# Edge counts in 16 bits summed by VectorE, paced weight pieces, and an own buffer beside three bias rows in a graph-network kernel

**Profile.** The page is one execution under the profiler, slowest core; times in us unless marked ns, Lnnn a source line. Parts: engine busy times, 40 slices in busy tenths (PEclk is TensorE's granted clock), DMA queues, the critical chain, the costliest instruction groups (busy, mean ns, idle before and its releaser), DMA issues.

```text
span 1158.8 us, 20920 instructions
## 1 busy us (share of the span) xinstructions
PE 1077.9 (93%) x6808; PEld 991.0 (86%) x6808; DVE 782.8 (68%) x1512; ACT 568.0 (49%) x1007; POOL 714.3 (62%) x982
## 2 busy tenths in 40 slices
PE   6889899889999999999999999999999999998597
PEld 6778787669989899889998899987999879998595
DVE  7898866646765667755676656666778857878524
ACT  7777765535522256123561235524576637666140
POOL 4553492746557665575755856489656867488662
PEclk9999999889999999999999999999999999999799
DMA  5100002230202302122021210222101100020101
GB/s 124 29 7 1 1 1 73 76 125 19 82 1 84 98 6 82 38 55 93 5 79 46 80 49 31 85 102 73 64 1 43 68 17 30 2 78 33 37 1 45
DMA packets 40305, 56.92 MB, mean 49 GB/s; under 512 B 13779, under 2 KB 14029, under 8 KB 40077
## 3 DMA queue, kind: packets, MB, share of 16 engines
q1 hardware_dynamic: 40202, 55.58, 15.0%
HBM read 51.44 MB, written 4.12 MB: 48 GB/s over the span
## 4 chain that ended last, share of the span: by engine, by line
PE 77%; DVE 9%; POOL 5%; issue 3%; ACT 2%; DMA 2%; DVEq 0%; POOLq 0%; SPq 0%; ACTq 0%; PEldq 0%
PE ps L338 43%; PE ps L1710 8%; PE ps L360 7%; PE ps L745 4%; PE ps L1998 3%; PE ps L2017 3%; DVE oh_d L640 2%; PE ps L2180 2%; PE ps L1684 1%; DVE oh_s L643 1%; PE ps L1964 1%; PE ps L1194 1%; PE ps L1207 1%; POOL w_lo L378 1%; DMA x<-x 1%
## 5 line engine op out<-in xcount | busy, mean ns | idle before, releaser
L378 POOL TENSOR_TENSOR w_lo<-w_raw,w_hi 128x512 fp32r<-128x512 f32 x152 | 203.5, 1339 | 12.7
L338 PE MATMUL ps<-yt_hi,w_hi 128*128 128x314 f32 x640 | 201.3, 315 | 3.9 <-DVE yt_lo L2082 3.8
L338 PE MATMUL ps<-yt_hi,w_lo 128*128 128x314 f32 x640 | 197.4, 308 | 0.0
L338 PE MATMUL ps<-yt_lo,w_hi 128*128 128x314 f32 x640 | 197.1, 308 | 0.0
L457 POOL TENSOR_SCALAR prob<-prob,rinv 125x628 f32<-125x628 f32 x160 | 126.2, 791 | 104.8 <-DVE rinv L442 85.9
L401 ACT ACTIVATE pt_hi<-ps 125x625 fp32r<-125x625 f32 x160 | 109.2, 694 | 103.7 <-PE ps L360 102.5
L375 POOL TENSOR_SCALAR w_hi<-w_raw 128x512 fp32r<-128x512 f32 x152 | 96.0, 632 | 72.1 <-DMA w_raw<-L_gnn_wo 38.5
L745 PE MATMUL ps<-oh_s,oh_d 125*125 125x314 bf16 x800 | 117.1, 303 | 23.6 <-DVE oh_s L643 17.7
L745 PEld LDWEIGHTS ps<-oh_s,oh_d 125*125 125x125 bf16 x800 | 105.5, 138 | 34.9 <-DVE oh_s L643 22.9
L338 PEld LDWEIGHTS ps<-yt_hi,w_hi 128*128 128x128 f32 x640 | 121.5, 190 | 5.9 <-issue 2.8
L338 PEld LDWEIGHTS ps<-yt_lo,w_hi 128*128 128x128 f32 x640 | 121.3, 190 | 0.2
(11 more groups left out here) (300 smaller groups left out, 2821.9 us busy)
## 6 DMA issues: line engine op xcount, KB each, us to landing
w_raw<-L_gnn_m_w SPq DMA_DIRECT2D x8, 1024.0 KB, 5.4
w_raw<-L_gnn_W SPq DMA_DIRECT2D x6, 1024.0 KB, 5.4
w_raw<-L_gnn_wv SPq DMA_DIRECT2D x4, 1024.0 KB, 6.5
w_raw<-L_gnn_wq SPq DMA_DIRECT2D x4, 1024.0 KB, 5.4
w_raw<-L_gnn_wk SPq DMA_DIRECT2D x4, 1024.0 KB, 7.5
w_raw<-L_gnn_wo SPq DMA_DIRECT2D x4, 1024.0 KB, 6.1
w_raw<-L_gnn_Wv SPq DMA_DIRECT2D x2, 1024.0 KB, 5.5
w_raw<-L_gnn_Wq SPq DMA_DIRECT2D x2, 1024.0 KB, 5.5
```

The lines of the kernel that those rows point to most:

```text
L338: ins = pe.matmul(out_ap, lhs(i, kk), rhs(j, kk), start=kk == 0 and n == 0, stop=kk == count - 1 and n == 2)
L378: pool.tensor_tensor(w[slot][1][:, kk, 0:cols], w_raw[slot][:, kk, 0:cols], w[slot][0][:, kk, 0:cols].bitcast(FP32), ALU.subtract).then_in ...
```

**Starting point.**

- time, median of 3 runs: 1162.89 us (1161.98 to 1163.72)
- the profiled execution: its time, span: 1160.6 us, 1158.8 us
- busy over the span: TensorE 1077.9 us, VectorE 782.8, GpSimd 714.3, ScalarE 568.0
- 30 to 60 us: TensorE busy 25.13 of 30 us, VectorE 26.32
- 60 to 90 us: TensorE 25.21, VectorE 29.66
- 90 to 120 us: TensorE 27.39, VectorE 24.69
- 210 to 240 us: TensorE 21.52, granted clock 0.83
- GpSimd in 0 to 145 us: 25 adds of high counts 20.5 us, 20 of low counts 17.3 us, 8 weight pieces 16.4 us (5.3 + 11.1), memset of `cnt` 2.7 us
- VectorE, one add of 125 x 314 counts: 0.713 us in the mean of 5 (at 138 to 143 us)
- VectorE, low half of `h`, L673: 5 subtractions, 0.679 us in the mean, within chunk 1
- masks done (L1079): 213.26 us
- weights of k: issued at 225.61 us, landed 10.6 us later
- VectorE from 230.72 to 238.17 us: no instruction

**Task.**

```python
edge_index = jnp.stack([src, dst])
h = jnp.maximum(_layernorm(x, axis=-1), 0.0)
x = x + _L0_gnn_ref(h, edge_index, ...)   # segment_sum(h[src], dst) + h, then two products
h = jnp.maximum(_layernorm(x, axis=-1), 0.0)
x = x + _L1_gnn_ref(h, edge_index, ...)   # two products, segment_sum
h = jnp.maximum(_layernorm(x, axis=-1), 0.0)
x = x + _L2_gnn_ref(h, edge_index, node_vec1, ...)  # 4 blocks of attention (4 heads) and MLP
h = jnp.maximum(_layernorm(x, axis=-1), 0.0)
x = x + _L3_gnn_ref(h, edge_index, ...)   # 2 layers of attention (8 heads), norm and MLP
return x
```

**Modification.** The sums of the counts, `below` and `above` become 16-bit integers in memory of their own; VectorE adds a chunk's five tiles in two wide operations, in the middle of the next chunk, and adds the identity with the first chunk. Only the last chunk's high counts (32 bits) are still added by GpSimd. GpSimd splits a weight piece each 14 edge tiles. The low half of `h` is made after the last one-hots. In the entry, `gt` gets memory of its own, the three rows are loaded as soon as the masks are done, ahead of the spill of x, and the four order tables are new. The diff is cut; of the tables two are shown.

```diff
@@ -22,7 +22,7 @@
 from concourse import mybir
 
 FP32, F32R = mybir.dt.float32, mybir.dt.float32r
-BF16, FP16, I32 = mybir.dt.bfloat16, mybir.dt.float16, mybir.dt.int32
+BF16, FP16, I32, I16 = mybir.dt.bfloat16, mybir.dt.float16, mybir.dt.int32, mybir.dt.int16
 ALU = mybir.AluOpType
 ACT = mybir.ActivationFunctionType
 
@@ -114,25 +114,25 @@
 
 
 ENTRY_PE = """
-- b0.0 b1.0 b2.0 b0.1 b1.1 b2.1 b3 b4 g0.0 g1.0 g0.1 g2.0 g1.1 g2.1 c1 g3.0 g3.1 f0.0 f0.1 f1.0 f1.1 f2.0 f2.1
-f3.0 c2 f3.1 o0.0 o1.0 o0.1 o1.1 o2.0 o2.1 o3.0 o3.1 o4.0 o4.1 y0 y1 y2 y3 y4 rA rB tA tB ga.0 ga.1 ga.2 m0 p0
-m1 p1 m2 m3 p2 p3 n1_0 p4 a1_0 m4 n1_1 n1_2 v0 a1_1 n1_3 a1_2 n1_4 v1 a1_3 v2 a1_4 v3 v4
+- b0.0 b1.0 b2.0 b0.1 b1.1 b2.1 b3 b4 g0.0 g0.1 g1.0 g2.0 g3.0 c1 g1.1 g2.1 g3.1 f0.0 f1.0 f0.1 f1.1 f2.0 f2.1
+c2 f3.0 f3.1 o0.0 o1.0 o0.1 o1.1 o2.0 o2.1 o3.0 o3.1 o4.0 o4.1 y0 y1 y2 y3 y4 rA rB tA tB ga.0 ga.1 ga.2 m0 p0
+p1 m1 m2 p2 m3 m4 p3 n1_0 p4 n1_1 a1_0 n1_2 a1_1 n1_3 v0 a1_2 v1 n1_4 a1_3 v2 a1_4 v3 v4
 """.split()
...
 ENTRY_POOL = """
-ai0 dg0 w1 dg1 xb0 xb1 xb2 dg2 ai1 ai2 wsp xb3 ai3 ai4 xb4 dg3 dg4 rd:o0 rn rd:o1 rd:o2 rd:o3 rd:o4 wv0 wv1 wq0
-wv2 wv3 wq1 yp rd:p0 rd:p1 rd2:0 rd:p2 rd2:1 rd:p3 rd2:2 rd:p4 rd2:3 wq2 rd2:4 wk0 wk1 wq3 wk2 wk3
+xb0 ai0 w1 dg0 rn ai1 xb1 xb2 dg1 dg2 ai2 xb3 ai3 ai4 dg3 xb4 wsp rd:o0 rd:o1 rd:o2 rd:o3 dg4 rd:o4 yp wv0 wv1
+wv2 wq0 wq1 wv3 wq2 rd:p0 rd:p1 rd:p2 rd2:0 rd2:1 rd:p3 rd2:2 rd:p4 rd2:3 rd2:4 wk0 wk1 wk2 wq3 wk3
 """.split()
 LOOP_PE = """
 q0.0 q0.1 k1.0 k0.0 k0.1 k1.1 q1.0 s0_0 s0_1 s0_2 - q1.1 s0_3 q2.0 s0_4 t0_0 s1_0 - t0_1 q2.1 s1_1 t0_2 - k2.0
@@ -473,14 +473,16 @@
     OH = 8
     oh_d = sb("oh_d", "qk", [R, OH, W], BF16, 1280)
     oh_s = sb("oh_s", "qk", [R, OH, H2], BF16, 1280 + OH * W * 2)
-    HALF = TILES * H2 * 4 + 8
     OHA = (1, 3, 5, 7)
     nsrcm = sb("nsrcm", "rows", [R, ET], FP32, 4480)
     nsrcv = sb("nsrcv", "rows", [R, ET], FP32, 5120)
     away = sb("away", "qk", [R, len(OHA), H2], BF16, 1280 + OH * W * 2 + OH * H2 * 2)
     offset = sb("offset", "pt", [R, 1])
-    above = sb("above", "ot", [R, TILES, H2], I32)
-    below = sb("below", "ot", [R, TILES, H2], FP32, HALF)
+    above = sb("above", "ot", [R, TILES, H2], I16)
+    below = sb("below", "ot", [R, TILES, H2], I16, 3200)
+    sums = sb("sums", "ot", [R, TILES, W], I16, 6400)
+    diagonal_ones = sb("diagonal_ones", "ot", [R, R], I16, 12800)
+    above_last = sb("above_last", "ot", [R, TILES, H2], I32, 13056)
     h_pair = pair("h", "yt", [R, TILES, D])
     bi = pair("bi", "pt", [R, TILES, W])
     b2row = sb("b2row", "cond", [R, D])
@@ -512,7 +514,7 @@
     s_cf = sem("counts_filled")
     s_last, s_fa, s_fd = sem("last_counts_added"), sem("counts_above_as_floats"), sem("counts_below_ready")
     s_above, s_below = sem("counts_above"), sem("counts_below")
-    s_added, s_zero = sem("counts_added"), sem("counts_set")
+    s_added, s_ident = sem("counts_added"), sem("identity_made")
     s_st0, s_rs0, s_hn0, s_hh, s_hl = sem("a_stats"), sem("a_rstd"), sem("a_norm"), sem("a_hhi"), sem("a_hlo")
     s_k, s_fw, s_row1, s_wl1 = sem("constants_and_pads"), sem("c_weights_ready"), sem("b2row_loaded"), sem("l1_w_loaded")
     s_noise, s_wszero, s_wsz = sem("c_noise_loaded"), sem("ws_zeroed"), sem("ws_constant_rows")
@@ -558,7 +560,6 @@
         pool.iota(node[:], [[1, W]], base=0, channel_multiplier=0,
                   allow_small_or_imprecise_dtypes=True).then_inc(s_node, 1)
         steps.done(pool.memset(ident[:], 0.0))
-        steps.done(pool.memset(cnt[:], 0.0))
         steps.wait(pool)
         steps.done(pool.affine_select(out=ident[:], in_=ident[:], compare_op=ALU.not_equal, fill=1.0, base=0,
                                       pattern=[[-1, 128]], channel_multiplier=1))
@@ -568,27 +569,7 @@
         steps.done(pool.memset(one[:], 1.0))
         steps.done(pool.memset(far[:], -NOEDGE))
         steps.wait(pool)
-        for m in range(TILES):
-            first, last = m * R, (m + 1) * R
-            middle = min(max(first, H2), last)
-            if middle > first:
-                pool.tensor_copy(cnt[:, m, first:middle], ident[0:R, 0:middle - first]).then_inc(s_zero, 1)
-            if middle < last:
-                pool.tensor_copy(cnt_i[:, m, middle:last], ident[0:R, middle - first:R]).then_inc(s_zero, 1)
-
-        def add(c):
-
-            for m in range(TILES):
-                n = c * TILES + m
-                before = (s_zero, TILES + 1) if c == 0 else (s_added, 2 * (n - TILES) + 2)
-                pool.wait_ge(*before)
-                if c < CHUNKS - 1:
-                    pool.wait_ge(s_below, n + 1)
-                    pool.tensor_tensor(cnt[:, m, 0:H2], cnt[:, m, 0:H2], below[:, m, :],
-                                       ALU.add).then_inc(s_added, 1)
-                pool.wait_ge(s_above, n + 1)
-                pool.tensor_tensor(cnt_i[:, m, H2:W], cnt_i[:, m, H2:W], above[:, m, :],
-                                   ALU.add).then_inc(s_added if c < CHUNKS - 1 else s_last, 1)
+        pool.sem_inc(s_ident, 1)
 
         for t in range(TILES):
             pool.wait_ge(s_st0, t + 1)
@@ -608,15 +589,17 @@
         pool.memset(mask[:, :, N:W], 0.0).then_inc(s_k, 1)
         for part in bi:
             pool.memset(part[:, :, N:W].bitcast(FP32), 0.0).then_inc(s_k, 1)
-        for c in range(CHUNKS):
-            add(c)
-            if c < 2:
-                pool.wait_ge(s_wl[c], 16)
-                split_weights(pool, steps, c, s_ws0[c])
-            if c == 2:
-                pool.wait_ge(s_hl, TILES)
-                pool.memset(act1[:], 1.0).then_inc(s_k, 1)
-                pool.memset(noise[:, N:W], 0.0).then_inc(s_k, 1)
+        for n in range(2 * C):
+            pool.wait_ge(s_ohu, 40 + 14 * n)
+            pool.wait_ge(s_wl[n // C], 16)
+            split_weights(pool, steps, n // C, s_ws0[n // C], [n % C])
+        pool.wait_ge(s_added, CHUNKS - 1)
+        for m in range(TILES):
+            pool.wait_ge(s_above, (CHUNKS - 1) * TILES + m + 1)
+            pool.tensor_tensor(cnt_i[:, m, H2:W], cnt_i[:, m, H2:W], above_last[:, m, :], ALU.add).then_inc(s_last, 1)
+        pool.wait_ge(s_hl, TILES)
+        pool.memset(act1[:], 1.0).then_inc(s_k, 1)
+        pool.memset(noise[:, N:W], 0.0).then_inc(s_k, 1)
 
     def count_dve(dve):
         steps = Steps(s_va)
@@ -647,10 +630,28 @@
 
             n = c * TILES + m
             dve.wait_ge(s_above, n + 1)
-            if c > 0:
-                dve.wait_ge(s_added, 2 * (n - TILES) + 2)
-            dve.scalar_tensor_tensor(out=below[:, m, :], in0=above[:, m, :], scalar=-PACK, in1=bank(n % 8),
-                                     op0=ALU.mult, op1=ALU.add).then_inc(s_below, 1)
+            high, lower = (sums[:, m, H2:W], sums[:, m, 0:H2]) if c == 0 else (above[:, m, :], below[:, m, :])
+            if c == CHUNKS - 1:
+                high = above_last[:, m, :]
+            dve.scalar_tensor_tensor(out=lower, in0=high, scalar=-PACK, in1=bank(n % 8), op0=ALU.mult,
+                                     op1=ALU.add).then_inc(s_below, 1)
+
+        def add(c):
+
+            dve.wait_ge(s_below, (c + 1) * TILES)
+            if c == 0:
+                dve.wait_ge(s_ident, 1)
+                steps.done(dve.tensor_copy(diagonal_ones[:], ident[0:R, 0:R]))
+                steps.wait(dve)
+                for m in range(TILES):
+                    here = sums[:, m, t_slice(m)]
+                    ins = dve.tensor_tensor(here, here, diagonal_ones[:], ALU.add)
+            else:
+                dve.wait_ge(s_added, c)
+                steps.done(dve.tensor_tensor(sums[:, :, 0:H2], sums[:, :, 0:H2], below[:], ALU.add))
+                total = cnt_i[:, :, H2:W] if c == CHUNKS - 2 else sums[:, :, H2:W]
+                ins = dve.tensor_tensor(total, sums[:, :, H2:W], above[:], ALU.add)
+            ins.then_inc(s_added, 1)
 
         for c in range(CHUNKS):
             for o in range(OH):
@@ -664,20 +665,22 @@
                     if o == OH - TILES:
                         dve.wait_ge(s_x0, 16)
                     dve_stats(dve, steps, o + TILES - OH, x[:, o + TILES - OH, :], s_st0)
+            if c > 0:
+                add(c - 1)
             with dve.Fori(2, CT // OH) as j:
                 for o in range(OH):
                     onehots(j * OH + (c * CT + o), o, False)
-            if c == 1:
-                for t in range(TILES):
-                    dve.wait_ge(s_hh, t + 1)
-                    dve.tensor_tensor(h_pair[1][:, t, :], res[:, t, :], h_pair[0][:, t, :].bitcast(FP32),
-                                      ALU.subtract).then_inc(s_hl, 1)
+        for t in range(TILES):
+            dve.wait_ge(s_hh, t + 1)
+            dve.tensor_tensor(h_pair[1][:, t, :], res[:, t, :], h_pair[0][:, t, :].bitcast(FP32),
+                              ALU.subtract).then_inc(s_hl, 1)
+        dve.wait_ge(s_added, CHUNKS - 1)
         for m in range(TILES + 1):
             if m < TILES:
                 unpack(CHUNKS - 1, m)
```

(45 more changed lines are left out.)

**Predicted.** TensorE was taken as the floor in counting, with VectorE slowed beside GpSimd's adds, and the late bias row as holding the entry. 1162.9 - 8 + 1.5 - 5 - 0.5 = 1150.9, taken as 1150.5 us; range 1144 to 1157 us.

**Outcome.** The edit saved 1.8% of the run time.

The changed kernel takes 1141.64 us (1141.23 to 1141.73, 4 runs) against 1163.14 us of the runs beside it (median of 4): 0.982 of the time, 95% interval 0.9804 to 0.9836, or 21.5 us less. The profiled execution took 1141.23 us, its span is 1139.4 us, with TensorE busy for 1072.8 us, VectorE 773.4, GpSimd 682.8.

What follows compares the result with a forecast made beforehand.

Steps and rivals of the forecast that it cites:

- the loss left over in a chunk: Edge counting: 2.5 us of loss assumed to stay in each chunk after the change, against 7.6, 4.8 and 2.7 us before.
- the floor: Edge counting: TensorE bounds a chunk, whose 160 matmuls at 0.137 us each need 21.9 us.
- 5 + 2 + 0.5: Edge counting: us to be gained in the three middle chunks, in order, part of 8 us in all.
- the subtractions for h: End of counting: five subtractions of 0.68 us each, now just before the last unpacking, cost about 1.5 us.
- the 0.5 forecast for it: Last chunk of edge counting: 0.5 us gained, the last term of the 8 us.
- The rows: Entry: bias rows loaded once masks are done, about 213 us, gain 5 us of up to 7.
- the weights of k: Entry: still landing after about 236 us and split on GpSimd, they give back some of the rows' up to 7 us.
- The tables: Entry: the new order tables gain 0.5 us.
- The other side: Counting: a wide add takes as long as five narrow ones, eight take 28.5 us, half delaying TensorE: about 1165 us; slower 0.04.

**Why the forecast had the sign and the cause right and the size too small.**

**What made the kernel faster.** Two thirds of the gain is edge counting (13.9 of 21.3 us by the traces), and the main cause is that VectorE no longer makes one-hots while GpSimd works on tables in the same memory. With nothing but GpSimd's 40 adds left out of the old kernel, its time fell from 1162.3 to 1151.6 us, and counting by 9.5 us. The other 4.4 us of counting lie between that kernel and the changed one, where mainly the weight pieces differ, one at a time in place of four in a row: set in two bursts again in the changed kernel, they cost 4.3 us by the medians (6.8 us of counting in the profiled execution, the slowest of its four). With both put back (adds whose result nobody reads, and bursts) the changed kernel took 1163.6 us, as long as before; that it meets the old time so closely is in part chance, since VectorE's own wide adds, new in the change, run into GpSimd's work there.

It is the engines running beside each other that costs, not a chain of waits through GpSimd: in counting the old trace has no wait of VectorE or ScalarE for GpSimd, the adds put back alone had nobody waiting for them and still cost 18 us, and the old kernel without its adds, the signals kept, gained 10.7 us. A pair of one-hots takes 0.66 us with GpSimd quiet, 1.15 to 1.86 beside adds or a split. The Trainium skill, "SBUF — State Buffer", section "Who interferes with whom", says that the two engines share a pair of ports, which one instruction holds to its end, and that `tensor_scalar` in a two-port mode is among those that want it. By that rule a one-hot in such a mode would wait for the GpSimd instruction under way, 0.8 us in the case of an add; the trace agrees as far as a pair loses 0.5 to 1.2 us, but no run here looked at the ports themselves or at the mode.

**The step that failed: the loss left over in a chunk.** The forecast read the floor from the trace (160 matmuls, 21.9 us) and then left 2.5 us of loss in each chunk on top, a number that no row gave. Measured are 22.43 us in each of the three middle chunks, with 154 matmuls at 0.135 us and one wait of 0.5 us for the second unpacked bank: 22.43 - 160 x 0.135 = 0.8 us. The old trace had it: wherever GpSimd was quiet, TensorE ran 110 matmuls without a gap. So the middle chunks gave 13.5 us where 7.5 were forecast (5 + 2 + 0.5). This is some 6 of the 9 us by which the forecast missed; the rest is the subtractions for h (1.5 us) and the entry, 7.3 us where 5.5 were counted. The last chunk gave 0.4, and the 0.5 forecast for it came from the same guess, so that hit is luck: there TensorE waits 1.0 us for ScalarE's one-hots, for which it didn't wait in the old kernel, and, as before, 2.1 us for the last counts.

**The subtractions for h.** The forecast took 1.5 us off the gain, since the five subtractions stand just before the last unpacking now. With them back in the second chunk counting ended at 129.25 us instead of 128.81, so no such loss is there; the time of that kernel, 1140.2 us, lies 1.4 us below the change's, but in the stretches behind counting, and the intervals of their ratios overlap. The term was about 1.5 us too much. (Counted from the kernel before beside each, that kernel gained 21.9 us and the change 21.5.)

**The rows.** The forecast saw rightly that the bias row, queued behind the spill and the weights of k, held the chain, and counted 5 of at most 7 us, the rest given back by the weights of k. Loaded late again in the changed kernel, the rows cost 3.7 us (1145.3 us), and VectorE's wait for the row was back with 6.12 us. The weights of k cost no wait: in the changed kernel they land 11.8 us after their issue at 210.4 us, and GpSimd, which comes to them at 222.39 us, splits them with no wait that the trace shows. But the split does give something back, in another way: it now runs beside VectorE's subtractions for the low half of V, which the old kernel did with GpSimd quiet, in 0.68 us each. The first row is of the kernel before, the others of the changed one, where both stand in the chain of waits:

```profile
247.24 0.68 DVE L1518 TENSOR_TENSOR v_lo<-vtmp,v_hi 125x512 fp32r<-125x512 f32 x1
```

```profile
227.37 1.48 DVE L1527 TENSOR_TENSOR v_lo<-vtmp,v_hi 125x512 fp32r<-125x512 f32 x1
...
229.60 1.68 DVE L1527 TENSOR_TENSOR v_lo<-vtmp,v_hi 125x512 fp32r<-125x512 f32 x1
```

With the old tables and only the rows early these subtractions are as slow (1.19 to 1.66 us), but the chain doesn't go through them, and the stretch from the second residual (x with the second small layer added) to the transposes in the first attention block fell from 85.15 to 78.06 us, 7.1 us, the full 7.46 us of VectorE's old wait but for 0.4.

**The tables.** The new order tables were counted as 0.5 us, and no more is to be seen while the rows are early: 151.72 us of entry with the old ones, 151.52 with the new ones (150.57 in the kernel with the subtractions for h moved back), and a time that was 2.6 us lower with the old ones (1139.0 us). With the rows late, the changed kernel, and so mainly its new tables, shortens the stretch before the transposes from 85.15 to 82.15 us: they hide part of the same wait. The two gains overlap, they don't add: 7.1 and 3.0 us alone, 7.7 together.

**The other side.** The forecast's strongest way to a slower kernel, that a wide add costs VectorE as much as five narrow ones (3.6 us), is refuted: 0.96 us each, 1.78 with the 32-bit output, and in the middle chunks the ring had the slack for them. In the last chunk the 32-bit one runs beside a weight piece, the chain goes through the one-hot behind it, and TensorE waits 0.2 us. Even with GpSimd's adds and weight pieces put back one took 2.04 us at most.

**Behind counting, the clock.** From the end of counting to the first residual (x with the first small layer added) the profiled execution took 1.86 us longer than before, from there to the second residual 1.54 us less, and neither is of the change's making: the changed kernel with only the rows loaded late, which runs the same program up to that load, took 54.80 and 18.31 us for them, against 57.16 and 16.87 in the change and 55.30 and 18.41 before. What differs is TensorE's granted clock. In the change it is 0.50 and 0.56, near the lower of its two levels, 1.2 GHz, after a stretch with 2.90 of 5 us busy (each line: stretch, length, busy us of PE, PEld, DVE, ACT, POOL, granted clock, DMA share, GB/s):

```profile
126.00:131.00 5.00, 2.90 (x21) 2.44 (x20) 4.28 (x6) 2.51 (x7) 3.94 (x6) 0.92 0.01 2
131.00:136.00 5.00, 3.26 (x15) 3.00 (x15) 2.96 (x4) 4.01 (x7) 4.75 (x7) 0.50 0.00 0
136.00:141.00 5.00, 5.00 (x23) 5.00 (x22) 4.42 (x7) 1.46 (x3) 0.31 (x1) 0.56 0.02 3
```

With the rows late:

```profile
131.00:136.00 5.00, 3.26 (x21) 3.00 (x20) 2.97 (x5) 4.36 (x8) 4.75 (x7) 0.82 0.00 0
136.00:141.00 5.00, 5.00 (x35) 4.87 (x34) 4.83 (x8) 2.35 (x4) 0.26 (x1) 1.00 0.01 3
```

Between 136 and 141 us TensorE does 23 matmuls in one and 35 in the other. In the next stretch it is the other way round, the change at full clock from 191 us on and the kernel before at 0.71 in the same place:

```profile
191.00:196.00 5.00, 4.69 (x28) 3.38 (x26) 0.73 (x2) 4.02 (x8) 4.83 (x6) 1.00 0.00 0
```

```profile
203.00:208.00 5.00, 5.00 (x22) 3.19 (x21) 3.07 (x3) 3.49 (x5) 4.83 (x5) 0.71 0.00 0
```

Why the clock came back later in one of two equal stretches stays open, and a microsecond or two of each comparison hangs on it.

**What to carry to other kernels.**

When two engines run together and one of them slows down, price it from the trace by the same instruction with the other engine quiet, and take the floor that those quiet stretches show as what you get back, with no extra loss put on by feel; then look whether another engine is late next, as ScalarE was in the last chunk. Work off the critical path is not free if it slows the engine that is on it: spread it in pieces small enough for the buffer between (one piece each 14 tiles cost nearly nothing, four in a row 2 us or more), or give it to the slowed engine itself in one wide operation. And two cures for the same wait don't add (7.1 and 3.0 us alone, 7.7 together): give the sum the larger one only. A difference of a microsecond or two between two profiled executions need not come from the change: compare the stretch with another kernel that runs the same instructions there, and read the granted clock beside it.

**What the runs showed of the hardware that was not expected.**

- One instruction that sums 1570 16-bit counts of 125 partitions takes 0.96 us on VectorE; a narrow add of 314 counts with a 32-bit float input and output took 0.71 us in the mean beside GpSimd's. With 16-bit inputs and a 32-bit output the wide one takes 1.78 us, also with GpSimd idle.
- GpSimd loses as well: beside that 1.78 us add the first half of a weight piece took 2.51 us, against 0.62 to 1.04 us in the seven pieces before it in the changed kernel.
- A stretch in which TensorE waits for one-hots can cost twice: in the kernel with the adds put back, after 6 us with 2.97 us busy, its granted clock was 0.51 for the next 6 us, and 80 matmuls took 13.74 us in place of 10.92.
